# Two graph layers on one core: the bias shift of the dense rows done by GpSimd in the message stage

**Trace summary.** The page is one execution under the profiler, slowest core; times in us unless marked ns, Lnnn a source line. Parts: engine busy times, 40 slices in busy tenths (PEclk is TensorE's granted clock), DMA queues, the critical chain, the costliest instruction groups (busy, mean ns, idle before and its releaser), DMA issues.

```text
span 1113.6 us, 11490 instructions
## 1 busy us (share of the span) xinstructions
PE 773.6 (69%) x3263; PEld 527.8 (47%) x3263; DVE 807.7 (73%) x2102; ACT 591.9 (53%) x1346; POOL 580.1 (52%) x519
## 2 busy tenths in 40 slices
PE   2455756575635999969975999299999997565300
PEld 2334544454432554535545999244555554565200
DVE  4599999888975998888965546479986554888800
ACT  1569998998883655646661222436554111455600
POOL 4567777777328888860000000678884000277774
PEclk9678777878656999989996655599999998756555
DMA  7285666474522223312222343212221000021110
GB/s 225 67 248 168 221 198 216 159 224 134 173 93 79 89 84 112 111 58 90 89 79 75 83 101 75 84 51 96 88 67 40 8 9 2 21 60 55 46 44 31
DMA packets 83375, 110.03 MB, mean 99 GB/s; under 512 B 13684, under 2 KB 66042, under 8 KB 83311
## 3 DMA queue, kind: packets, MB, share of 16 engines
q1 hardware_dynamic: 65087, 86.36, 24.4%
q0 software_dynamic: 15680, 21.55, 6.5%
q10 hardware_dynamic: 2544, 1.38, 0.5%
HBM read 74.94 MB, written 44.89 MB: 108 GB/s over the span
## 4 chain that ended last, share of the span: by engine, by line
PE 25%; issue 23%; POOL 23%; DVE 19%; ACT 4%; DMA 3%; SPq 1%; POOLq 0%; DVEq 0%; ACTq 0%
PE ps_y L566 18%; POOL out L425 8%; POOL xs L388 8%; DVE work L1033 7%; POOL xd L388 6%; DVE st L900 4%; PE ps_k L573 3%; ACT stage L667 3%; PE ps_t L552 2%; DVE st L890 1%; DVE stage L894 1%; DMA typB<-typ_rows 1%; DVE ys L951 1%; ACT xd L683 1%; DMA out<-stage 1%
## 5 line engine op out<-in xcount | busy, mean ns | idle before, releaser
L667 ACT ACTIVATE stage<-stage,nm,rs 128x128 f32<-128x128 f32 x800 | 314.6, 481 | 55.3 <-DVE nm L885 55.3
L566 PE MATMUL ps_y<-work,wr 128*128 128x512 f32 (+1 forms) x784 | 320.1, 557 | 20.8 <-DVE work L1033 18.4
L1033 DVE SCALAR_TENSOR_TENSOR work<-typB,opT 128x896 f32<-128x896 uint8 x196 | 220.9, 1127 | 79.6 <-PE ps_y L566 79.4
L566 PEld LDWEIGHTS ps_y<-work,wr 128*128 128x128 f32 x784 | 144.5, 193 | 193.3 <-issue 98.4
L388 POOL DMA_INDIRECT xs<-h_table,posI x98 | 121.1, 1235 | 179.2 <-issue 177.3
L425 POOL DMA_INDIRECT out<-xd,outI x98 | 107.1, 1093 | 144.7 <-ACT xd L683 115.1
L388 POOL DMA_INDIRECT xs<-x_table,posI x98 | 130.1, 1328 | 65.3 <-DMA x_table<-xd 35.7
L388 POOL DMA_INDIRECT xs<-in_x,srcI x98 | 103.0, 1051 | 49.3 <-issue 28.9
L388 POOL DMA_INDIRECT xd<-in_x,dstG x98 | 103.8, 1059 | 30.8 <-issue 29.6
L890 DVE BATCH_NORM_STATS2 st<-stage 128x6 f32<-128x128 f32 x400 | 82.9, 277 | 21.4 <-ACT opT L631 11.4
L661 ACT ACTIVATE sd<-df,epsc 128x20 f32<-128x20 f32 (+3 forms) x55 | 17.1, 311 | 137.5 <-DVE df L880 137.5
(11 more groups left out here) (184 smaller groups left out, 1037.6 us busy)
## 6 DMA issues: line engine op xcount, KB each, us to landing
stage<-in_x SPq DMA_DIRECT2D x39, 640.0 KB, 4.2
out<-stage SPq DMA_DIRECT2D x39, 640.0 KB, 3.0
x_table<-xd SPq DMA_DIRECT2D x14, 448.0 KB, 4.5
h_table<-work SPq DMA_DIRECT2D x14, 448.0 KB, 3.3
work<-in_src SPq DMA_DIRECT2D x13, 448.0 KB
ys<-in_edge_attr SPq DMA_DIRECT2D x6, 896.0 KB, 9.0
sameB<-same_rows SPq DMA_DIRECT2D x42, 112.0 KB
typB<-typ_rows SPq DMA_DIRECT2D x28, 112.0 KB, 4.0
```

Of the source, the lines that this page charges most:

```text
L566: mm = pe.matmul(ps_y[:, u, lo:hi], wr[:, r, :], rows, start=(r == 0), stop=(r == R - 1))
L667: ins = a.activation(slot(c)[:, r, :], slot(c)[:, r, :], ACT.Identity, bias=nm[:, h, n:n + 1], scale=rs[:, h, n:n + 1])
L1033: STT(work[:, n % 2, :], typB[:, m % 2, :], float(r), opT[:, g % 2, :], ALU.is_equal, ALU.mult).then_inc(m_mask[j], 1)
```

**Starting point.**

| what | value |
|---|---|
| time, median of 3 runs | 1115.96 us (1112.64 to 1119.61) |
| profiled execution: time / span | 1115.51 us / 1113.6 us |
| granted TensorE clock, mean | 0.784 |
| busy, share of the span: PE | 773.6 us, 69% |
| PE weight load | 527.8 us, 47% |
| DVE (VectorE) | 807.7 us, 73% |
| ACT (ScalarE) | 591.9 us, 53% |
| POOL (GpSimd) | 580.1 us, 52% |
| chain that ended last | PE 25%, issue 23%, POOL 23%, DVE 19% |

**Computes.**

```python
def reference(x, src, dst, edge_attr_128, edge_type_8, ...):
    # x: 50000 x 128 f32; src, dst: 12500 node numbers, sorted by dst; edge_attr_128: 12500 x 128; edge_type_8 in 0..7
    def _L0(node_features, edge_features, src, dst, W_node, b_node, W_edge, b_edge, W_msg, b_msg):
        h = node_features @ W_node.T + b_node
        e = edge_features @ W_edge.T + b_edge
        msg = (h[src] + e) @ W_msg.T + b_msg
        s = segment_sum(msg, dst, n)
        deg = segment_sum(ones, dst, n)
        return s / maximum(deg, 1.0)[:, None]

    def _L1(x, W, att_q, att_k, bias, src, dst, edge_type):
        h = x
        for l in range(2):
            xw = einsum('nf,rfg->rng', h, W[l])
            out_j, out_i = xw[edge_type, src], xw[edge_type, dst]
            logits = leaky_relu((out_i @ att_q[l] + out_j @ att_k[l])[:, 0], 0.2)
            alpha = segment_softmax(logits, dst, n)
            h = relu(segment_sum(alpha[:, None] * out_j, dst, n) + bias[l])
        return h

    x = layernorm(x + _L0(x, edge_attr_128, src, dst, ...))
    return layernorm(x + _L1(x, ..., src, dst, edge_type_8))
```

**Change tried.** In the message stage, VectorE no longer adds the shift row to the chunk; GpSimd does it. GpSimd waits for the first normalization of the chunk, adds, and raises a new semaphore, b_shift, on which VectorE waits where its add stood. In GpSimd's order the add for group g-2 stands between the x[src] and the x[dst] gathers of group g; the last two follow the last gather. The other stages keep the add on VectorE.

```diff
--- before.py
+++ after.py
@@ -203,7 +203,7 @@
         wqk_p = sem("wqk_p"); wqk_s = sem("wqk_s"); prol_d = sem("prol_d"); k_r = sem("k_r")
         pro = sem("dve_steps")
 
-        b_sum = sem("b_sum"); b_sd = sem("b_sd"); b_rs = sem("b_rs"); b_norm1 = sem("b_norm1"); b_norm2 = sem("b_norm2")
+        b_shift = sem("b_shift"); b_sum = sem("b_sum"); b_sd = sem("b_sd"); b_rs = sem("b_rs"); b_norm1 = sem("b_norm1"); b_norm2 = sem("b_norm2")
 
         p_step = sem("p_step"); p_row = sem("p_row"); p_ready = sem("p_ready")
 
@@ -389,6 +389,10 @@
                         out=buf[:, t, :], out_offset=None, in_=table,
                         in_offset=bass.IndirectOffsetOnAxis(ap=idx[:, t:t + 1], axis=0), **extra).then_inc(sems[u], 16)
 
+            def shift(k):
+                pool.wait_ge(b_norm1, k)
+                nc.gpsimd.tensor_tensor(slot(k - 1), slot(k - 1), mid(relu_row[:, 1, :], BR), ALU.add).then_inc(b_shift, 1)
+
             pool.wait_ge(src_r, 1)
             for g in range(NG):
                 if g == 1:
@@ -400,12 +404,16 @@
                     pool.wait_ge(dst_r, 1)
                 elif g == 1:
                     pool.wait_ge(a_ys, 1)
+                else:
+                    shift(K_A + g - 2)
                 if g * G + G > S0 and (g - 1) * G + G <= S0:
                     pool.wait_ge(prol_d, 1)
                     pool.wait_ge(flags_out, 32)
                     pool.wait_ge(mix_s, 2)
                     pool.wait_ge(wqk_s, 1)
                 gather(g, xd, x, dstG, xd_in)
+            for k in range(K_A + NG - 2, K_A + NG):
+                shift(k)
             for j in range(2):
                 pool.wait_ge(p_ready, 1)
                 if j == 1:
@@ -974,7 +982,7 @@
                 T.wait()
                 dve.sem_inc(x_used, 1)
                 row_stats(xd, g, h, XD)
-                search(g, lambda n: bulk_shift(k) if n == 0 else bulk_second(k, range((n - 1) * 4, min(n * 4, BR))))
+                search(g, lambda n: dve.wait_ge(b_shift, g + 1) if n == 0 else bulk_second(k, range((n - 1) * 4, min(n * 4, BR))))
                 sums(k, 0, W).then_inc(b_sum, 1)
                 if g < NG - 1:
                     spread_steps(g + 1)
```

**Estimate beforehand.** GpSimd's queue was taken to pace most of the message stage: 2.95 us added less 1.05 us given back, net 1.9 us a group, 12 x 1.9 = 23 us. Forecast 1139 us, range 1120 to 1153; slower by over 1%: 0.83.

**Outcome.** New time over old: 1.0208, so slower.

The changed kernel takes 1139.55 us (median of 10 runs, 1133.01 to 1145.37) where the kernel before takes 1116.24 us (median of 10): ratio 1.0208, 95% interval 1.0176 to 1.0241, which is slower by 23.3 us (interval 19.6 to 26.9 us).

A forecast was written before the change was run, and what follows sets the result against it.

The forecast's parts named there:

- GpSimd's queue paces the stage: Message stage: GpSimd issues gathers back to back, 19.37 us a group, waiting for nobody; VectorE waits for it most of the stage.
- the sum: Message stage: net 1.9 us a group on GpSimd, VectorE tied to its pace almost from the first group: 12 x 1.9 = 23 us.
- The price of the add: GpSimd's queue: the added add takes 2.65 us, double a copy's scaled 1.33 us; 2.95 us with 0.30 us before it.
- The give-back: GpSimd's gathers: without VectorE's add beside it, a gather takes 0.94 instead of 1.99 us, returning 1.05 us a group.
- The end of the stage: Last groups: VectorE leaves group 12's shift at about 315 instead of 293.6 us; the last group, waiting for ScalarE, gains nothing.
- The rival: Message stage: add costs GpSimd only 1.3 us, VectorE's load limits the first half; about 1113 us, no separate chance given.

**Why the prediction was right.**

**GpSimd's queue paces the stage: right, and the main cause.** The change is slower because it puts a 2.9 us add, once in each group, into the queue of the engine that waits for nobody in most of this stage; from one group to the next this queue took 19.37 us before and takes 20.94 us now. That work in this queue costs time even where no one waits for it was shown by a kernel that kept VectorE's add and gave GpSimd an add of the same 1280 columns on an unused tile (3.2 to 4.9 us long in its trace): 1150 us against 1117 us. That the length of the add is what counts was shown by cutting it to a tenth, in the same place, with the same waits: the add became 2.44 us shorter, a group 2.36 us, and the kernel took 1110.2 us instead of 1139.6 us. One half of the step was too strong: in the first half of the stage VectorE did not yet wait for GpSimd in the kernel before, which is taken up below under the sum.

**The price of the add: 2.65 us assumed, 2.90 us measured.** It was assumed as double the time of GpSimd's copy, scaled to 1280 columns. The extra was made up by a gap smaller than assumed: the add follows its gather at once and the next gather comes 0.16 us later, so that it fills 2.78 us of the queue (from 173.51, where the next gather would have started, to 176.29) where 2.95 us were forecast. VectorE does the same add in 1.49 us, a factor of 1.95. The Trainium skill (GPSIMD Engine Reference, Engine selection) gives about 2 for operations with two inputs; the trace agrees.

**The give-back: 1.05 us forecast, 1.23 us measured.** The long gathers of one group before took 1.99, 1.17 and 1.57 us, 1.91 us over the usual 0.94 in all; in the changed kernel 0.99 and 1.57 us, 0.68 us over. So by these terms a group of GpSimd grew by 2.78 - 1.23 = 1.55 us, by the traces from 19.37 to 20.94 us, 1.57 us, not by the 1.9 us that were forecast. How much comes back hangs on where VectorE's add meets a gather: put back into the changed kernel on an unused tile, in two pieces, it lengthened a gather by only 0.19 us.

**The sum: 12 x 1.9 = 23 us was forecast, and 23.3 us measured, but not with these terms.** Eleven groups at 1.57 us are 17.3 us. What was left out of the sum is the lead. Before, GpSimd ran ahead at the start, and VectorE, at the pace of its own loop (18.15 us a group, 17.2 us of it busy and 0.52 us waiting for ScalarE), used that lead up by group 7, where it began to wait for gathered rows. Here are VectorE's running sums of groups 1 and 12 in the kernel before:

```profile
74.58 2.08 DVE L951 TENSOR_TENSOR_SCAN ys<-sameB,tail,ys 128x896 f32<-128x896 uint8 x1
...
281.76 2.08 DVE L951 TENSOR_TENSOR_SCAN ys<-sameB,tail,ys 128x896 f32<-128x896 uint8 x1
```

That is 207.2 us for 11 groups, 18.83 us a group, faster than GpSimd's 19.37. With the shift of a group behind the gathers of two groups later VectorE can't use the lead, and goes at GpSimd's pace from the first group on: the same two marks stand at 77.89 and 308.26 us, 230.4 us apart. The difference is 23.2 us, 17.3 for the slower queue and 5.9 for the lead. With the order alone changed and the add left on VectorE the kernel took 5.9 us more than before (interval 4.6 to 9.0 us); in its trace the same marks are 7.3 us further apart than before, some 2 us of it from a queue of 19.55 instead of 19.37 us a group, so the two 5.9s agree only roughly. The prediction said that VectorE would be tied to GpSimd's pace almost from the first group on, but priced it as if it had been so before. The two misses, 22.8 us for the queue instead of 17.3 and nothing for the lead instead of 5.9, cancelled. That the forecast came within 1 us of the measured 1139.55 us is luck; its direction is not.

**The end of the stage: forecast as no gain, and it was a small loss.** The last two adds of the changed kernel, and the first gather of the next stage, on GpSimd:

```profile
298.91 2.89 POOL L394 TENSOR_TENSOR stage<-stage,relu_row 128x1280 f32<-128x1280 f32 x1
...
318.63 2.89 POOL L394 TENSOR_TENSOR stage<-stage,relu_row 128x1280 f32<-128x1280 f32 x1 [7.54 <-ACT stage L675]
336.75 2.89 POOL L394 TENSOR_TENSOR stage<-stage,relu_row 128x1280 f32<-128x1280 f32 x1 [15.22 <-ACT stage L675]
353.53 1.02 POOL L388 DMA_INDIRECT xs<-x_table,posI  x1 [13.89 <-DMA x_table<-xd]
```

Both adds wait for ScalarE's first normalization (7.54 and 15.22 us) with the gathers done. There the loop from VectorE's statistics over ScalarE to GpSimd's add and back sets the pace. Group 12 took 0.95 us longer than before (19.72 against 18.77 us from sums to sums) and group 13, from its sums to the posI cast that opens the next stage, 0.79 us longer. Group 12's shift was forecast to be over at about 315 us, and was at 321.5 us. With the first group (0.74 us longer) the stage, from its first running sums on, grew by 25.7 us in these two executions. So the 23.2 us of the eleven groups in the middle aren't the whole of it, and that they equal the 23.3 us between the medians is chance too.

**The rival (1113 us, the add at 1.3 us and VectorE as the limit of the first half)** had the second half of its condition partly right: VectorE did go at 18.15 us a group, the pace of its own loop, through several groups of the first half. It failed on the add's length and on the order, which ties VectorE to GpSimd just there.

**What to carry to other kernels.**

Before work is moved to an engine because another one is busier over the whole span, look for the engine that never waits in the stage at hand: here GpSimd, at 52% of the span, issued its gathers with nothing but about 0.30 us between them, and VectorE, at 73%, came to wait for it. The busy share inside the stage doesn't tell it either: from 50 to 320 us of the kernel before GpSimd is busy 67% and VectorE 92%, since the 0.30 us before each of GpSimd's gathers count as idle. Where a consumer is made to wait for work that stands behind later work in such an in-order queue, it also loses what it drew from the queue's lead, here some 5 to 6 us; this is found with a kernel that has the order but not the work.

**What the runs showed of the hardware.**

A gather that GpSimd starts while VectorE is in an add with both operands in SBUF isn't over until 0.81 to 0.83 us after the end of that add. It is so in all eleven such cases of groups 1 to 11 in the kernel before, for gathers of 1.18 to 2.02 us, and in all eleven of the kernel with the order alone changed, for gathers of 2.15 us (such as that of 222.50, beside the add of 222.34 us). For VectorE's running sums it is 0.74 to 0.76 us (the gathers of 1.57 or 1.58 us, all twelve in the changed kernel). In the message stage a gather that was already under way when the add began took its usual 0.94 us. The cost of such a meeting therefore depends on a few tenths of a microsecond of phase: between nothing and 1.2 us for the add. In the next stage one gather of the kernel before, issued at 345.28 us inside another VectorE instruction that the add followed without a gap (at 345.98 us), took 3.06 us and ended 0.87 us after the add.

The Trainium skill (SBUF — State Buffer, Who interferes with whom) infers that an add with two operands in SBUF doesn't stall the descriptors of GpSimd's DMAs. Here the traces show that the gather as a whole is held up by it, and the measurement decides; whether it is its descriptors or the reading of its row numbers from SBUF that waits, the profile doesn't show.

Two adds at once, on VectorE and GpSimd, both on SBUF, seen in the last two groups of the changed kernel with VectorE's add put back. VectorE's piece of 1024 columns began first, at 319.23 us, and took its usual 1.22 us; GpSimd's add, begun at 319.89 us, took 3.30 us instead of 2.90 us; VectorE's next piece, 256 columns and 0.42 us long elsewhere, took 2.99 us and was over 0.28 us after GpSimd's add. In the group behind it GpSimd's add began first, at 338.71 us, and took 2.88 us, while VectorE's piece of 1024 columns, begun at 339.45 us, took 3.23 us and was over 1.09 us after it. In these three meetings the one that began later was held until about the end of the other, and the other was not lengthened. Not every record fits that order: in the kernel with GpSimd's add on an unused tile, a VectorE instruction recorded from 294.31 us, 0.51 us ahead of GpSimd's add, took 2.93 us where 0.2 us is usual. The same section of the Trainium skill says that a VectorE instruction with two inputs in SBUF contends with a GpSimd instruction that reads SBUF, and the trace agrees.
